# Low words of the expert weights on GpSimd, the experts' column between the one-hot groups, and fp16 one-hots in a graph and mixture-of-experts kernel

## The chip, the cores and the metric

The kernel runs on one core of a Trainium2 chip. Its time is the device time of one execution in microseconds; less is better. All times below are microseconds unless marked ns, and places in the profile are microseconds from the start of the span.

## The reference

```python
xn = _layernorm(x)                                   # x: 2500 x 512
x = x + gnn(xn, src, dst, edge_type)                 # 8 + 8 relation weights, 42500 edges, summed by node, relu
      + mix(xn)                                      # linear attention, 8 heads
x = x + ffn(_layernorm(x))

# ffn, for 8 experts, each row goes to its best 2:
logits = xf @ gate_w + router_gamma
probs = softmax(logits); rw, sel = top_k(probs, 2)
combine = sum(one_hot(sel, 8) * rw[..., None], axis=1)
eo = einsum('nl,eld->end', xf, expert_w) + expert_b[:, None, :]
mod = gam[:, None, None] * eo + bet[:, None, :]
out = einsum('ne,end->nd', combine, mod)
```

All is fp32. The change touches the ffn part alone.

## The kernel before, in words

The 2500 rows are padded to 2560, 20 tiles (NT) of 128. An fp32 product is made from two words of each operand, a high word in fp32r (ScalarE's copy) and a low word, the rest (a subtraction on VectorE): `three` issues high x high, high x low and low x high, so 12 matmuls for a tile of 512 (KC = 4 slices of the contraction). Every engine has its program, and semaphores order them; each engine, and each queue of transfers, takes its program strictly in order.

The graph part and the mixing part run until about 1917. Then comes the ffn part, in four stages.

**Tile loop.** VectorE: `x_part(i)` finishes row tile i (L1343) and takes its statistics (L1346 to L1354 for four tiles), GpSimd makes the power -1/2 of four variances (L559), VectorE's `nb_part` a bias of them, ScalarE's `zf` normalises into G (L719), TensorE transposes (L935), ScalarE cuts the high word `sph` (L729), VectorE's `t_lo` the low word `spl` (L1363), TensorE makes the gate logits. In the same loop, from tile 8 on, ScalarE copies two high words of the expert weights (`hi_x`, L704) and VectorE makes the two low words belonging to them (`lo_x`, L1338), 24 of 32 in the loop. `lo_x(n)` waits for `w_hi`, which `hi_x(n)` raises, and raises `w_lo`. The weights of eight experts come in eight loads `load_x` on SP's queue: two at the start, five once the last `x_part` has made its tile (`f_x1`), because their place is freed then, and the last when the transposes are done.

**Routing.** VectorE alone, on tiles of at most 160 columns: softmax over 8 logits (L1384 to L1390, the Exp on ScalarE), ranks (L1394 to L1400), running sums, offsets per expert, slots (to L1430). The fourth row of `rt`, `rt[:, 3]`, holds the first tile of each expert.

**One-hots.** The token list is a product: for each of 2 x 20 row tiles `oh_p` (place in the tile of 128, L1436, a slice of the tensor Wraw) is the stationary operand and `oh_t` (number of the expert tile, one of NSL = 47, times the token number, L1438 and L1440, in the tensor tbl) the moving one (L954, 128x47 into bank 6). VectorE makes four at a time in a group, 10 groups, in two buffers; from the third group on it waits until TensorE has read the one before the last. TensorE's 40 matmuls for j = 0 and 40 for j = 1 add up in one bank. VectorE then copies the list as int32 into `toks` (L1445), makes the last eight low words, the weights `cgw` of the two choices (L1449 to L1452), and the column `ecol` that tells TensorE which expert a tile belongs to (seven comparisons L1457 on one partition, each with a wait, then L1458).

**Experts.** GpSimd's queue, having waited for `toks`, gathers the rows of each of the 47 tiles from memory into HS (L566); TensorE waits for `e_col`, transposes (L962), ScalarE and VectorE cut the two words (L744, L1462), and TensorE waits for all 32 `w_lo` before the first product. Then the rows are gathered back and added with their weights.

GpSimd's program around the change, in order: five powers (L559), then waits for the stores of the normalised rows, the wait for `toks`, and the gathers. The plain fp32 one-hots are written as

```python
oh_p = Wraw[:, :, :].rearrange("p a (b c) -> p a b c", c=P)
oh_t = tf[:, 4 * P:4 * P + 8 * NSL].rearrange("p (a b c) -> p a b c", a=2, b=4)
```

Of the kernel before, what the change touches and what calls it, by code (L numbers as in the profile page):

```python
# [5 lines left out]
F32 = mybir.dt.float32  # L6
F32R = mybir.dt.float32r
F16 = mybir.dt.float16
I32 = mybir.dt.int32
ALU = mybir.AluOpType  # L10
# [3 lines left out]
P = 128  # L14
N = 2500
NT = 20
NPAD = NT * P
D = 512
KC = D // P
# [13 lines left out]
NX = 8  # L33
NI = 16
NSL = (2 * NPAD - NX) // P + NX
# [7 lines left out]
SELF, WQ, WK, WV, WO, WX = 16, 17, 18, 19, 20, 21  # L43
# [78 lines left out]
def build(nc, x, src, dst, et, w_all, b_all, gam_col, bet_col, insT, gate, rmod, gamw, betw, out,  # L122
          hh_d, ht_d, xn_d, tab_d):
    with ExitStack() as ctx:
        def sb(name, shape, dt=F32):
            return ctx.enter_context(nc.sbuf_tensor(name, shape, dt))
# [31 lines left out]
        Wraw = sb("Wraw", [P, 2, D])  # L158
# [3 lines left out]
        iotaf = sb("iotaf", [P, P])  # L162
# [32 lines left out]
        tokn = sb("tokn", [P, NT])  # L195
        ecol = sb("ecol", [1, NSL], I32)
        id8 = sb("id8", [P, NX, NX])
        g8 = sb("g8", [NX, 2])
        psb = [ctx.enter_context(nc.psum_tensor(f"ps{i}", [P, D], F32)) for i in range(8)]
# [18 lines left out]
        def raw_x(c, n=1):  # L218
            T, o = (xf[:, :, :, :], 0) if c < 20 else (umf, 20) if c < 28 else (gf4, 28)
            return T[:, c - o:c - o + n, 1, :] if n > 1 else T[:, c - o, 1, :]  # L220

        rt = fts[:, 0:16 * NX].rearrange("p (a b) -> p a b", b=NX)
        cgw = fts[:, 16 * NX:16 * NX + 2 * NT].rearrange("p (a b) -> p a b", a=2)
        oi = fts[:, 16 * NX + 2 * NT:16 * NX + 4 * NT + NSL].bitcast(I32)
        slot, toks = oi[:, 0:2 * NT].rearrange("p (a b) -> p a b", a=2), oi[:, 2 * NT:2 * NT + NSL]

        tf = tbl[:, :, :].rearrange("p a b -> p (a b)").bitcast(F32)
        cT = tf[:, 0:4 * P]
        oh_p = Wraw[:, :, :].rearrange("p a (b c) -> p a b c", c=P)
        oh_t = tf[:, 4 * P:4 * P + 8 * NSL].rearrange("p (a b c) -> p a b c", a=2, b=4)  # L230

        bf = brd[:, :, :].rearrange("p a b -> p (a b)")
        nr = NT * NX
        r_ex, r_c, r_rk, r_m, r_pos, r_tmp = (bf[:, i * nr:(i + 1) * nr] for i in range(6))
# [4 lines left out]
        def by_t(a):  # L239
            return a.rearrange("p (t e) -> p t e", e=NX)  # L240
# [72 lines left out]
        S = sem  # L313
        XO = (0, 4, 5, 1, 2, 3, 6, 7)
# [164 lines left out]
        def _(pool):  # L479
            ch = Chain(pool, "pool_ch")  # L480
# [10 lines left out]
                               pattern=[[1, P]], channel_multiplier=-1)  # L491
# [3 lines left out]
                               pattern=[[-1, P]], channel_multiplier=1).then_inc(S("k_id"), 1)  # L495
# [3 lines left out]
            def power(g):  # L499
# [13 lines left out]
                               base=N - (NT - 1) * P, pattern=[[0, 1]], channel_multiplier=-1)  # L513
            ch(pool.memset(id8[:], 0.0))
            pool.affine_select(out=id8[:], in_=id8[:], compare_op=ALU.not_equal, fill=1.0, base=0,
                               pattern=[[1, NX], [-1, NX]], channel_multiplier=0).then_inc(S("k_tri"), 1)
            pool.iota(tokn[:], pattern=[[P, NT]], base=0, channel_multiplier=1,
                      allow_small_or_imprecise_dtypes=True).then_inc(S("k_tokn"), 1)
            power(2)
            power(3)  # L520
# [36 lines left out]
            for g in range(NT // 4):  # L557
                pool.wait_ge(S("f_ve"), g + 1)
                pool.tensor_tensor(rs[:, 4 * g:4 * g + 4], ve[:, 4 * g:4 * g + 4], mhalf[:, 0:4], ALU.pow).then_inc(S("f_rs"), 1)  # L559

            pool.wait_ge(S("f_st0"), 16 * 3)
            pool.wait_ge(S("f_st1"), 16 * 2)
# [434 lines left out]
        def _(dve):  # L997
            ch = Chain(dve, "dve_ch")
# [230 lines left out]
            for k in range(KC):  # L1229
                a = dve.tensor_scalar(isb[:, k, :], ones[:], isum[:, k:k + 1], None, ALU.mult)  # L1230
# [101 lines left out]
            dve.wait_ge(S("m_y"), NT)  # L1332
            dve.wait_ge(S("st_ad"), NP)

            def lo_x(n):
                c = KC * XO[n // KC] + n % KC
                dve.wait_ge(S("w_hi"), KC * WX + n + 1)
                dve.tensor_tensor(We[:, c, 1, :], raw_x(c), We[:, c, 0, :].bitcast(F32),  # L1338
                                  ALU.subtract).then_inc(S("w_lo"), 1)

            def x_part(i):

                dve.scalar_tensor_tensor(at(i), at(i), 0.0, zmix(i), ALU.max, ALU.add).then_inc(S("f_x1"), 1)  # L1343
                if i % 4:
                    dve.wait_ge(S("f_x1"), i)
                    dve.bn_stats(stn[:, i % 4 - 1, :], at(i - 1))  # L1346
                if i % 4 == 3:
                    dve.wait_ge(S("f_x1"), i + 1)
                    ch(dve.bn_stats(stn[:, 3, :], at(i)))
                    for t in range(i - 3, i + 1):  # L1350
                        a = dve.bn_aggr(mv[:, t, :], stn[:, t % 4, :])
                    ch(a)
                    q = slice(i - 3, i + 1)
                    dve.tensor_scalar(ve[:, q], mv[:, q, 1], EPS, None, ALU.add).then_inc(S("f_ve"), 1)  # L1354

            def nb_part(g):
                q = slice(4 * g, 4 * g + 4)
                dve.wait_ge(S("f_rs"), g + 1)
                dve.scalar_tensor_tensor(nb[:, q], mv[:, q, 0], -1.0, rs[:, q], ALU.mult, ALU.mult).then_inc(S("f_nb"), 1)

            def t_lo(i):
                dve.wait_ge(S("f_hi"), i + 1)
                dve.tensor_tensor(spl[:, i % 2, :], psb[4 + i % 2][:], sph[:, i % 2, :].bitcast(F32),  # L1363
                                  ALU.subtract).then_inc(S("f_lo"), 1)
# [7 lines left out]
            for i in range(NT):  # L1372
                if i % 4 == 0 and 4 <= i <= 12:
                    nb_part(i // 4 + 1)
                if i + 8 < NT:
                    x_part(i + 8)
                t_lo(i)
                if i >= 8:
                    lo_x(2 * (i - 8))
                    lo_x(2 * (i - 8) + 1)  # L1380

            dve.wait_ge(S("f_gl"), NT // 4)
            lg = r_tmp
# [8 lines left out]
            for e in range(NX):  # L1392
                if e:
                    dve.tensor_tensor(r_gt[:, :, e, 0:e], by_t(r_ex)[:, :, 0:e], by_t(r_ex)[:, :, e:e + 1].to_broadcast([P, NT, e]), ALU.is_ge)  # L1394
                a = dve.tensor_tensor(r_gt[:, :, e, e:NX], by_t(r_ex)[:, :, e:NX], by_t(r_ex)[:, :, e:e + 1].to_broadcast([P, NT, NX - e]), ALU.is_gt)
# [21 lines left out]
            for j in range(2):  # L1417
                ch(dve.tensor_scalar(by_e(r_m), rk_et, float(j), None, ALU.is_equal))
                ch(dve.tensor_tensor(r_tmp, r_m, r_pos, ALU.mult))
                ch(dve.tensor_reduce(posf[:, j, :], r_tmp.rearrange("p (e t) -> p t e", e=NX), AX.X, ALU.add))  # L1420

            si, mi, ti = (rt[:, 6 + 3 * i:6 + 3 * i + 3, :].bitcast(I32).rearrange("p a b -> p (a b)") for i in range(3))
            for j in range(2):
                ch(dve.tensor_scalar(si[:, 0:NT], posf[:, j, :], -1.0, float(NSL * P - 1), ALU.add, ALU.min))
                dve.tensor_scalar(mi[:, 0:NT], si[:, 0:NT], P - 1, None, ALU.bitwise_and)
                ch(dve.tensor_scalar(ti[:, 0:NT], si[:, 0:NT], 7, None, ALU.arith_shift_right))
                dve.scalar_tensor_tensor(slot[:, j, :], mi[:, 0:NT], float(NSL), ti[:, 0:NT], ALU.mult, ALU.add).then_inc(S("slot"), 1)
                plo, phi = r_pos[:, 0:NT], r_pos[:, NT:2 * NT]
                dve.tensor_copy(plo, mi[:, 0:NT])
                ch(dve.tensor_copy(phi, ti[:, 0:NT]))  # L1430
                for g in range(NT // 4):
                    m = j * NT // 4 + g
                    t = slice(4 * g, 4 * g + 4)
                    if m >= 2:
                        dve.wait_ge(S("oh_pe"), 4 * (m - 1))
                    dve.tensor_tensor(oh_p[:, m % 2], iotaf[:].unsqueeze(1).to_broadcast([P, 4, P]),  # L1436
                                      plo[:, t].unsqueeze(2).to_broadcast([P, 4, P]), ALU.is_equal)
                    ch(dve.tensor_tensor(oh_t[:, m % 2], iotaf[:, 0:NSL].unsqueeze(1).to_broadcast([P, 4, NSL]),  # L1438
                                         phi[:, t].unsqueeze(2).to_broadcast([P, 4, NSL]), ALU.is_equal))
                    dve.tensor_tensor(oh_t[:, m % 2], oh_t[:, m % 2],  # L1440
                                      tokn[:, t].unsqueeze(2).to_broadcast([P, 4, NSL]), ALU.mult).then_inc(S("oh"), 4)
                if j == 0:
                    dve.wait_ge(S("slot"), 1)
            dve.wait_ge(S("oh_pe"), 2 * NT)
            dve.tensor_copy(toks, psb[6][:, 0:NSL]).then_inc(S("toks"), 1)  # L1445
            for c in range(2 * (NT - 8), NX * KC):
                lo_x(c)

            ch(dve.tensor_tensor(by_t(r_ex), by_t(r_ex), rg[:, NX:2 * NX].unsqueeze(1).to_broadcast([P, NT, NX]), ALU.mult))  # L1449
            for j in range(2):  # L1450
                ch(dve.scalar_tensor_tensor(r_tmp, r_rk, float(j), r_ex, ALU.is_equal, ALU.mult))
                ch(dve.tensor_reduce(cgw[:, j, :], by_t(r_tmp), AX.X, ALU.add))  # L1452

            ec = r_tmp[0:1, 0:NSL]
            ch(dve.memset(ec, 0.0))
            for e in range(1, NX):
                ch(dve.scalar_tensor_tensor(ec, iotaf[0:1, 0:NSL], rt[0:1, 3, e:e + 1], ec, ALU.is_ge, ALU.add))  # L1457
            dve.tensor_scalar(ecol[:], ec, float(KC * 2 * D), None, ALU.mult).then_inc(S("e_col"), 1)  # L1458

            def e_lo(i):  # L1460
                dve.wait_ge(S("e_hi"), i + 1)
# [65 lines left out]
```

## Time and profile before

| | us |
|---|---|
| median of 3 executions | 2248.41 (2247.18 to 2248.95) |
| the profiled execution | 2247.53 |
| its span | 2245.8 |
| TensorE matmul busy | 2079.1 (93%) |
| VectorE busy | 1777.4 (79%) |
| GpSimd busy | 1351.2 (60%) |
| ScalarE busy | 727.6 (32%) |

The profile lists for each engine what it did when. Busy time of matmuls is modelled, since they are pipelined; it says that TensorE had work, not that it ran at its peak. The granted clock is the share of full speed that TensorE had: 1.00 is 2.4 GHz and 0.50 is 1.2 GHz. In the slices of 56 us it is 0.8 or more until 1909 and from 2021 to 2133, and 0.6 between them.

### The profile page before, as it was taken

Reading aid. Unit: us, or ns where it says so; the run is one execution under the profiler, and the core shown is the slowest. Engines: PE = TensorE matmul, PEld = TensorE weight load, DVE = VectorE, ACT = ScalarE, POOL = GpSimd, SP = SyncE. Lnnn points to the kernel's source line nnn. Section 1 sums busy time; section 2 is a strip of 40 time slices with the busy share of each in tenths; the row PEclk is TensorE's granted clock in tenths of the full one; section 3 lists DMA queues with packets and bytes.
Section 4 is the critical chain, followed back from the end, with each engine's and each line's share of the span. In section 5 each row is a group of like instructions: output and inputs, shape, how many; then the busy total and the mean of one; then the engine's idle time right before and its main releaser. Section 6 shows DMA issues by size and latency. Waiting matters only on the chain.

```text
span 2245.8 us, 29995 instructions
## 1 busy us (share of the span) xinstructions
PE 2079.1 (93%) x9624; PEld 1604.2 (71%) x9624; DVE 1777.4 (79%) x3576; ACT 727.6 (32%) x1022; POOL 1351.2 (60%) x1198
## 2 busy tenths in 40 slices
PE   6999899999999999999999789999899999559985
PEld 4878777777778888888888556666677777447861
DVE  5698988998888888887888778777889997784447
ACT  3200000000013333333333356656666665431110
POOL 1007777777627777777777677777777772002325
PEclk9999999999999999999999899999999999669995
DMA  5523322222137777778777867666667764334547
GB/s 206 181 104 124 106 91 91 86 90 77 50 95 230 243 247 245 222 250 241 245 230 242 225 206 234 210 212 199 208 188 214 215 206 103 140 124 151 163 147 244
DMA packets 175663, 397.79 MB, mean 177 GB/s; under 512 B 35710, under 2 KB 36094, under 8 KB 175508
## 3 DMA queue, kind: packets, MB, share of 16 engines
q0 software_dynamic: 77216, 218.64, 34.5%
q1 hardware_dynamic: 98292, 177.22, 22.3%
q8 instruction: 80, 1.31, 0.2%
q14 instruction: 75, 0.61, 0.1%
HBM read 283.21 MB, written 112.53 MB: 176 GB/s over the span
## 4 chain that ended last, share of the span: by engine, by line
PE 81%; DVE 13%; issue 2%; DMA 2%; ACT 1%; POOL 1%; DVEq 1%; SPq 0%; ACTq 0%; POOLq 0%
PE ps L750 18%; PE ps L752 18%; PE ps L751 17%; PE ps L780 7%; PE ps L781 7%; PE ps L772 5%; DVE Gr L1146 1%; DVE HS L1137 1%; DVE G L1069 1%; PE ps L806 1%; PE ps L888 1%; PE ps L962 1%; PE ps L835 1%; PE ps L856 1%; DVE G L1070 1%
## 5 line engine op out<-in xcount | busy, mean ns | idle before, releaser
L750 PE MATMUL ps<-Wh,xTh 128*128 128x512 f32 x1600 | 650.3, 406 | 15.7 <-DVE Wl L342 9.8
L752 PE MATMUL ps<-Wh,xTl 128*128 128x512 f32 x1600 | 630.6, 394 | 0.0
L751 PE MATMUL ps<-Wl,xTh 128*128 128x512 f32 x1600 | 629.6, 393 | 0.0
L553 POOL DMA_INDIRECT G<-h_heads,tbl x366 | 460.7, 1259 | 208.2 <-issue 120.4
L528 POOL DMA_INDIRECT table_scratch<-msg x333 | 330.8, 993 | 221.0 <-DVE msg L1076 119.7
L597 ACT ACTIVATE spp<-G 128x1024 fp32r<-128x1024 f32 x232 | 245.3, 1059 | 417.2 <-PE ps L781 213.4
L750 PEld LDWEIGHTS ps<-Wh,xTh 128*128 128x128 f32 x1600 | 303.5, 190 | 93.2 <-DVE Wl L342 10.7
L752 PEld LDWEIGHTS ps<-Wh,xTl 128*128 128x128 f32 x1600 | 303.1, 189 | 66.8
L751 PEld LDWEIGHTS ps<-Wl,xTh 128*128 128x128 f32 x1600 | 303.9, 190 | 60.9
L1137 DVE TENSOR_TENSOR HS<-ps,brd 128x512 f32<-128x512 f32 x320 | 220.3, 688 | 156.0 <-PE ps L752 146.1
L1152 DVE TENSOR_TENSOR acc<-ps,acc 128x512 f32 x372 | 254.4, 684 | 102.6 <-PE ps L781 93.9
L553 POOL DMA_INDIRECT G<-h_tails,tbl x210 | 251.0, 1195 | 76.0 <-issue 58.2
L1146 DVE TENSOR_TENSOR Gr<-G,spp 128x1024 fp32r<-128x1024 f32 x232 | 282.6, 1218 | 11.0 <-ACT spp L597 10.8
L780 PE MATMUL ps<-spp,ohr 128*128 128x512 f32 x548 | 225.3, 411 | 29.6 <-DVE Gr L1146 20.2
L553 POOL DMA_INDIRECT xb<-h_tails,tbl x162 | 197.5, 1219 | 59.0 <-issue 44.8
L338 ACT ACTIVATE Wh<-Wraw 128x512 fp32r<-128x512 f32 x80 | 49.7, 624 | 563.9 <-DMA Wraw<-in_w_all 444.6
L781 PE MATMUL ps<-Gr,ohr 128*128 128x512 f32 x464 | 184.0, 397 | 0.0
L780 PEld LDWEIGHTS ps<-spp,ohr 128*128 128x128 f32 x548 | 103.9, 190 | 69.1 <-DVE Gr L1146 31.6
L566 POOL DMA_INDIRECT HS<-xn_scratch,fts x47 | 45.3, 963 | 153.8 <-PE ps L962 98.3
L772 PE MATMUL ps<-G 128*128 128x372 f16 x666 | 121.1, 322 | 0.0
L1143 DVE TENSOR_TENSOR ohr<-iotaf,tbl 128x256 fp32r<-128x256 f32 x274 | 115.1, 420 | 0.0
L1090 DVE TENSOR_SCALAR G<-G 128x128 f16<-128x128 f16 x333 | 110.2, 331 | 0.0
(284 smaller groups left out, 3124.8 us busy)
## 6 DMA issues: line engine op xcount, KB each, us to landing
h_heads<-HS SPq DMA_DIRECT2D x160, 256.0 KB, 2.0
h_tails<-HS SPq DMA_DIRECT2D x160, 256.0 KB, 3.6
Wraw<-in_w_all SPq DMA_DIRECT2D x84, 256.0 KB, 4.0
xb<-xn_scratch SPq DMA_DIRECT2D x60, 256.0 KB, 3.9
h_heads<-Wraw SPq DMA_DIRECT2D x47, 256.0 KB, 2.0
xb<-in_betw SPq DMA_DIRECT2D x32, 256.0 KB, 3.8
G<-h_heads,tbl POOLq DMA_INDIRECT x366, 4.5
table_scratch<-msg POOLq DMA_INDIRECT x333
```

The lines of the kernel that those rows point to most:

```text
L528: pool.indirect_dma_start(out=tab_d, out_offset=bass.IndirectOffsetOnAxis(ap=adr[:, c:c + 1], axis=0), in_=pay[:, c, :], in_offset=None).t ...
L553: pool.indirect_dma_start(out=raw(st)[:, j, :], out_offset=None, in_=hh_d if st < SH else ht_d, in_offset=bass.IndirectOffsetOnAxis(ap=tbl ...
L597: act.activation(high(st), raw(st), ACT.Copy).then_inc(S("st_hi"), 1)
L750: a = pe.matmul(ps, lh(k), rh(k), start=first and k == 0, stop=False)
L751: a = pe.matmul(ps, lh(k), rl(k), start=False, stop=False)
L752: a = pe.matmul(ps, ll(k), rh(k), start=False, stop=k == KC - 1)
L772: a = pe.matmul(psb[5 + j][:, 0:TH], so_p[:, c % SO, j, :], so_t[:, c % SO, :], start=c == 0, stop=c == EC - 1)
L780: pe.matmul(ps, hot(st)[:, j, :], high(st)[:, j, :], start=j == 0, stop=False)
L781: a = pe.matmul(ps, hot(st)[:, j, :], low(st)[:, j, :], start=False, stop=j == 1)
L1137: dve.tensor_tensor(to, psb[i % HB][:], brd[:, q % 2, :], ALU.add).then_inc(S("h_ev"), 1)
L1146: dve.tensor_tensor(low(st), raw(st), high(st).bitcast(F32), ALU.subtract).then_inc(S("st_lo"), 1)
L1152: dve.tensor_tensor(acc[:, bass.ds(col, D)], pair_bank(st)[:], acc[:, bass.ds(col, D)], ALU.add).then_inc(S("st_ad"), 1)
```

## The change

Three things are done. The subtraction `lo_x` goes from VectorE to GpSimd: all 32 stand in GpSimd's program between the last power and the wait for the stores. The column `ecol` is made between the one-hot groups, one instruction behind each of groups 0 to 8, with a semaphore `e_cnt` in place of the chained waits; VectorE waits for `e_col` before it goes on behind the token list, since that reuses `r_tmp`. And both one-hots are written as fp16, their comparisons still from fp32 inputs. For the token numbers to be exact in fp16, 1280 (NPAD // 2) is subtracted from `tokn` at its making and added again where the list is copied.

```diff
-        oh_p = Wraw[:, :, :].rearrange("p a (b c) -> p a b c", c=P)
-        oh_t = tf[:, 4 * P:4 * P + 8 * NSL].rearrange("p (a b c) -> p a b c", a=2, b=4)
+        oh_p = Wraw[:, :, :].rearrange("p a b -> p (a b)")[:, 0:4 * P].bitcast(F16).rearrange("p (a b c) -> p a b c", a=2, b=4)
+        oh_t = tf[:, 4 * P:4 * P + 4 * NSL].bitcast(F16).rearrange("p (a b c) -> p a b c", a=2, b=4)
...
-            pool.iota(tokn[:], pattern=[[P, NT]], base=0, channel_multiplier=1,
+            pool.iota(tokn[:], pattern=[[P, NT]], base=-(NPAD // 2), channel_multiplier=1,
...
                 pool.tensor_tensor(rs[:, 4 * g:4 * g + 4], ve[:, 4 * g:4 * g + 4], mhalf[:, 0:4], ALU.pow).then_inc(S("f_rs"), 1)
+
+            for n in range(NX * KC):
+                c = KC * XO[n // KC] + n % KC
+                pool.wait_ge(S("w_hi"), KC * WX + n + 1)
+                pool.tensor_tensor(We[:, c, 1, :], raw_x(c), We[:, c, 0, :].bitcast(F32),
+                                   ALU.subtract).then_inc(S("w_lo"), 1)
...
-            def lo_x(n):
-                c = KC * XO[n // KC] + n % KC
-                dve.wait_ge(S("w_hi"), KC * WX + n + 1)
-                dve.tensor_tensor(We[:, c, 1, :], raw_x(c), We[:, c, 0, :].bitcast(F32),
-                                  ALU.subtract).then_inc(S("w_lo"), 1)
...
                 t_lo(i)
-                if i >= 8:
-                    lo_x(2 * (i - 8))
-                    lo_x(2 * (i - 8) + 1)
...
+            ec = r_tmp[0:1, 0:NSL]
+
+            def expert_of_tile(m):
+                if m == 0:
+                    dve.memset(ec, 0.0).then_inc(S("e_cnt"), 1)
+                elif m < NX:
+                    dve.wait_ge(S("e_cnt"), m)
+                    dve.scalar_tensor_tensor(ec, iotaf[0:1, 0:NSL], rt[0:1, 3, m:m + 1], ec, ALU.is_ge, ALU.add).then_inc(S("e_cnt"), 1)
+                elif m == NX:
+                    dve.wait_ge(S("e_cnt"), NX)
+                    dve.tensor_scalar(ecol[:], ec, float(KC * 2 * D), None, ALU.mult).then_inc(S("e_col"), 1)
...
                                       tokn[:, t].unsqueeze(2).to_broadcast([P, 4, NSL]), ALU.mult).then_inc(S("oh"), 4)
+                    expert_of_tile(m)
...
-            dve.tensor_copy(toks, psb[6][:, 0:NSL]).then_inc(S("toks"), 1)
-            for c in range(2 * (NT - 8), NX * KC):
-                lo_x(c)
-
+            dve.tensor_scalar(toks, psb[6][:, 0:NSL], float(NPAD // 2), None, ALU.add).then_inc(S("toks"), 1)
+            dve.wait_ge(S("e_col"), 1)
...
-            ec = r_tmp[0:1, 0:NSL]
-            ch(dve.memset(ec, 0.0))
-            for e in range(1, NX):
-                ch(dve.scalar_tensor_tensor(ec, iotaf[0:1, 0:NSL], rt[0:1, 3, e:e + 1], ec, ALU.is_ge, ALU.add))
-            dve.tensor_scalar(ecol[:], ec, float(KC * 2 * D), None, ALU.mult).then_inc(S("e_col"), 1)
```

## Rows read from the trace of the kernel before

**Rows 1.** Windows: busy us and instructions of each engine, granted clock, DMA share, GB/s.

```profile
core 0: us, PE busy (x) PEld busy (x) DVE busy (x) ACT busy (x) POOL busy (x), PEclk, DMA share, GB/s
1850.00:1900.00 50.00, 49.71 (x261) 39.15 (x260) 42.10 (x68) 29.84 (x48) 18.50 (x16) 1.00 0.52 118
...
1980.00:1990.00 10.00, 1.45 (x8) 1.26 (x8) 8.36 (x33) 4.65 (x10) 0.00 (x0) 0.52 0.34 105
...
2050.00:2100.00 50.00, 50.00 (x251) 41.27 (x250) 21.31 (x31) 8.97 (x15) 14.60 (x16) 1.00 0.55 166
```

**Rows 2.** Chain that ended last, 1840 to 2060: start, us, what.

```profile
1957.34 5.41 DMA UM<-in_w_all
...
1979.47 0.59 ACT HS L710
...
2004.57 8.85 PE ps L954 x40
2013.65 4.86 DVE We L1338 x8
...
2022.63 1.13 PE ps L962 x4
```

**Rows 3.** Timeline of VectorE: start, us, line, operation, tiles, count, idle before it.

```profile
1956.63 0.68 DVE L1343 SCALAR_TENSOR_TENSOR acc<-acc,xb 128x512 f32<-128x512 f32 x1
...
1977.81 0.68 DVE L1363 TENSOR_TENSOR spl<-ps,sph 128x512 fp32r<-128x512 f32 x1
...
1980.57 0.32 DVE L1384 TENSOR_TENSOR brd<-ps,rg 128x160 f32<-128x160 f32 x1 [0.88 <-PE ps L927]
...
1994.00 0.69 DVE L1436 TENSOR_TENSOR Wraw<-iotaf,brd 128x512 f32<-128x512 f32 x1
...
2013.44 0.21 DVE L1445 CAST fts<-ps 128x47 int32<-128x47 f32 x1 [2.03 <-PE ps L954]
...
2020.36 2.00 DVE L1457 SCALAR_TENSOR_TENSOR brd<-iotaf,fts,brd 1x47 f32<-1x47 f32 x7
```

**Rows 4.** Timeline of ScalarE, its walk over tiles 12 to 19.

```profile
1962.77 1.15 ACT L704 ACTIVATE We<-UM 128x512 fp32r<-128x512 f32 x2 [4.05 <-DMA UM<-in_w_all]
...
1976.71 0.57 ACT L729 ACTIVATE sph<-ps 128x512 fp32r<-128x512 f32 x1
```

**Rows 5.** Line L772, the sort stage's fp16 weight loads: ns min/median/max.

```profile
L772 PEld LDWEIGHTS ps<-G x666: 94/98/102, 301.9 to 653.2; 128*128 128x128 f16 x167
```

**Rows 6.** Waits, 1990 to 2030: us in total, times, longest.

```profile
DVE Wraw L1436 <- PE ps L954: 2.7, 6, 0.7
```

**Rows 7.** Timeline of TensorE, the first expert matmul.

```profile
2025.24 0.79 PE L750 MATMUL ps<-We,sph 128*128 x1 [0.64 <-DVE spl L1462]
```

**Rows 8.** Timeline of GpSimd: the last power, the first and the third gather.

```profile
1959.20 1.01 POOL L559 TENSOR_TENSOR rs<-ve,mhalf 128x4 f32<-128x4 f32 x1 [11.08 <-DVE ve L1354]
2014.43 1.30 POOL L566 DMA_INDIRECT HS<-xn_scratch,fts  x1 [54.22 <-DVE fts L1445]
...
2017.78 0.95 POOL L566 DMA_INDIRECT HS<-xn_scratch,fts  x1 [0.30 <-issue]
```

**Rows 9.** Line L566, the gathers of the expert tiles.

```profile
DMA to landing us min/median/max: 3.4/3.6/4.6
```

**Rows 10.** Lines of GpSimd: busy us, mean ns, idle before.

```profile
L484 POOL MEMSET acc<- 64x512 f32 x1 | 0.5, 519 | 0.1
...
L490 POOL TENSOR_SCALAR_AFFINE_SELECT ltri<-ltri 128x128 f32<-128x128 f32 x1 | 0.3, 292 | 0.1
...
L512 POOL TENSOR_SCALAR_AFFINE_SELECT vbias<-vbias 128x1 f32<-128x1 f32 x1 | 0.2, 186 | 0.1
```

**Rows 11.** Timelines of GpSimd and of VectorE near 1294.

```profile
1294.05 1.76 POOL L553 DMA_INDIRECT xb<-h_tails,tbl  x1 [0.30 <-issue]
...
1293.77 1.22 DVE L1146 TENSOR_TENSOR Gr<-G,xTh 128x1024 fp32r<-128x1024 f32 x1
1294.91 0.68 DVE L1152 TENSOR_TENSOR acc<-ps,acc 128x512 f32 x1
```

**Rows 12.** Timeline of all engines, 606 to 608.

```profile
606.78 0.39 DVE L1091 TENSOR_SCALAR G<-G 128x128 f16<-128x128 f16 x1
...
606.87 3.59 POOL L536 TENSOR_TENSOR rs<-ve,mhalf 128x20 f32<-128x20 f32 x1
```

## The prediction

> **What bounds the kernel now.** The windows view of the last third [rows 1] shows where the change lies: until 1900 us TensorE works nearly all the time, then for some 110 us it doesn't; VectorE does most, and between 1980 and 1990 us TensorE is busy for 1.45 of 10 us at a granted clock of 0.52, nearly all of it at the lower of its two levels. In the expert tiles TensorE is full again. So what the change touches can count in one stretch, 1917 to 2025 us, and there only along the chain that ends last [rows 2]. That chain goes through four stations. (a) The x_part of the last tile, whose end lets the five weight loads start: the load into UM is issued at 1957.34 and takes 5.41 us. (b) ScalarE's walk over tiles 12 to 19, then gate_out at 1979.47. (c) The routing arithmetic on VectorE, and the one-hots with TensorE's matmuls. (d) After the token list, eight low words on VectorE (4.86 us), the weights' column, the list of experts, and only then the expert tiles at 2022.63.
>
> **Part 1: the low words leave VectorE, before routing.** In the tile loop three pairs of them stand ahead of the last x_part (pairs of i = 8, 9, 10; one word takes 4.86 / 8 = 0.61 us, [rows 2]), 3.6 us in all. Without them ScalarE's own work for tiles 9 to 11 sets the pace, and I place the last x_part at 1953.1 where it was at 1956.63 [rows 3]: 3.5 us earlier. The loads and ScalarE's copy at 1962.77 [rows 4] shift with it. From there ScalarE is the slower engine (13.9 us from 1962.77 to the last sph at 1976.71, [rows 4]), and that stays. At its end the last spl began at 1977.81, 0.5 us after sph was complete, because two low words stood in front. So routing starts 3.5 + 0.5 = **4.0 us earlier**, near 1976.6 for L1384, which was at 1980.57 [rows 3].
>
> **Part 2: one-hots.** VectorE's two instructions per group keep their duration: iotaf, the slots and tokn stay fp32, and an instruction with fp32 inputs and fp16 output has no row that says it gets faster. What changes is TensorE's side. L954 now takes 8.85 us for 40 matmuls, 0.22 us each [rows 2]; a fp16 weight load of the sort stage, of the same 128x128, takes 98 ns [rows 5]. The fp16 matmul has only 47 columns, so I take the weight load as its pace: 0.10 to 0.11 us, and 0.22 if nothing is won. With it TensorE needs 0.45 us per group of four, VectorE about 1.33, so VectorE's six waits for TensorE, 2.7 us [rows 6], go away, and the wait of 2.03 us ahead of the token list [rows 3] falls to about 0.65: 4.1 us less. Between the groups come the nine small instructions for the experts' column. With a wait after each they take 2.00 us for seven [rows 3]; behind unrelated work only their issue counts, about 0.11 us each (from the small instructions of the routing, whose starts lie 0.08 to 0.13 apart), 1.0 us in all, and their semaphore is long up. Sum **3.1 us earlier**; 0 if fp16 wins nothing, since TensorE would then hide the small ones too. The added 1280 costs nothing: it replaces a cast of 0.21 us.
>
> **Part 3: behind the token list.** From the list (2013.44) to the first expert matmul (2025.24, [rows 7]) it was 11.8 us. Now the eight low words and the column are gone from there, and the gather is the last to come: it starts 0.99 us after the list [rows 3, 8], lands 3.6 us later [rows 9], and from transpose to matmul it was 2.6 us (2022.63 to 2025.24). That makes 7.2 us, or 8.2 with the longest landing, 4.6. I take 7.5: **4.3 us earlier**. The four cgw instructions still stand behind the list, 1.8 us, under the gather. The first gather took 1.30 us beside the low words, the third 0.95 [rows 8]; I leave that out.
>
> All that VectorE gives up is worth 4.0 + 3.1 + 4.3 = 11.4 us.
>
> **Part 4: what GpSimd takes on.** Thirty-two subtractions of 128x512, queued behind its last power (L559) and ahead of the gathers. The power ended at 1960.2 [rows 8]; by part 1 it ends 3.5 us earlier, at 1956.7. No row shows a wide two-input instruction on GpSimd. Below: one stream of elements. The memset of 512 takes 519 ns, the select of 128 columns 292 and of one column 186 [rows 10]: 0.19 us plus 0.83 ns an element, so 0.62 us. If the two inputs are read one after the other, 0.19 + 2 x 0.43 = 1.04; if the write isn't overlapped either, 1.47. The farthest row is the power itself: 1.01 us for 4 elements [rows 8], 3.59 for 20 [rows 12], 161 ns an element, 82 us per subtraction. It computes a power element by element and the others stream, so I keep that to a few chances in a hundred. I take 1.1, the two reads and a short gap.
>
> Is it hidden? At 1.1 us and no disturbance they end at 1956.7 + 35 = 1992, while the token list comes near 2006, and ScalarE, which feeds them, makes a pair every 2.2 us. So by time alone the queue is free for the gathers, up to about 1.5 us each.
>
> But the two engines get in each other's way. A gather of POOL, whose shortest takes 0.95 us, takes 1.76 when it starts at 1294.05, and L1146 of VectorE, with two SBUF inputs, streams from 1293.77 to 1294.91, when the next starts [rows 11]. The excess of 0.81 us is what was left of it, 0.86. The opposite direction shows faintly: when the power at 606.87 reads its 20 elements, the instruction L1091 of VectorE takes 0.39 us [rows 12] where its neighbours take 0.31, and those after it are not slowed in the power's other 3.2 us. So the hold covers the reading. A power reads 20 elements in a moment; a subtraction reads 1024 for most of its time.
>
> The Trainium skill (SBUF — State Buffer, "Who interferes with whom") says that a VectorE instruction with two SBUF inputs and a GpSimd instruction that reads SBUF exclude each other, the later one waiting for the whole of the other. By it the sum is the one below; if only the direction seen at 1294 held, it would be 11.4 us less.
>
> **The price of it.** Until routing VectorE does only spl, which has one input in PSUM. At the first routing instruction with two SBUF inputs (1977.4, some 0.8 after L1384) GpSimd has done 20.7 / 1.1 = 18.8 subtractions; 13.2 are left. The routing instructions are small: 48 of them lie in the 13.4 us between L1384 and L1436 [rows 3]. Without the nine that read PSUM or reduce, 39 can be held, 0.34 us apart. A subtraction gets in between any two of them, as the gather at 2014.43 got in between two low words: its 1.30 us are 0.35 over the third's, which is what was left of the word that ran [rows 8]. So each remaining subtraction costs VectorE 1.1 less the 0.35 that it has elsewhere to go: 13.2 x 0.75 = **9.9 us later**, all on the chain. GpSimd is through before the one-hots, and nothing more is late.
>
> **Sum.** -11.4 + 9.9 = -1.5 us. The profiled execution took 2247.53 us (span 2245.8 and 1.7 around it), so 2246.0 for one like it; the median is 0.9 higher, so **2246.9 us**. By the duration of one subtraction, (32 - 20.7 / c) x (c - 0.35) - 11.4: at 1.04 it gives -3, at 1.16 zero, at 1.47 +8.7. At 0.62 ScalarE's feed leaves eight of them behind, 8 x 0.27 = 2.2, so -9.2.
>
> The Trainium skill (GPSIMD Engine Reference, "Elementwise — side-by-side cycle accounting") gives 4497 ns for a tensor_tensor of 2048 fp32 elements where VectorE takes 2293; by that ratio on the 0.61 us of a low word, an estimate, a subtraction is 1.19 us and the sum +0.8; no row here shows one.
>
> **Rivals.**
> 1. GpSimd's reads don't hold VectorE up at all. For it: beside the power of 3.59 us VectorE lost only 0.1 [rows 12]. Against: that power reads 20 elements, and [rows 11] has a hold of full length in the other direction. Then the whole 11.4 us is kept: 2237.0. Chance 0.13.
> 2. They do so in part (a hold shorter than the instruction, or several VectorE instructions slipping through before one subtraction), or the subtraction is nearer 0.8 us. With half the price, 5.0: 2242.0. Nothing in the rows excludes it. Chance 0.22.
> 3. The other side: the subtraction takes 1.3 us or more, because reads and write follow one another or the conversion to fp32r costs. It is the same hold, dearer and longer, and decides from c = 1.32, where the sum passes +4.5; at 1.47 the time is 2257. Chance 0.15, with 0.02 of it for far longer ones, which would also make the gathers late.
> 4. The fp16 matmul is no faster: 3.1 us are lost of the gain, 2250.0. The weight loads of [rows 5] speak against it. Chance 0.05.
>
> The forecast itself, c of 1.0 to 1.3 with the hold, has 0.45; its own range is 2244 to 2252. TensorE's clock adds to it either way: the stretch starts at the lower level and ends at the upper [rows 1]; 512 columns are 0.43 us at 1.2 GHz and 0.21 at 2.4, so that six expert matmuls more or fewer before it rises are 1.3 us.
>
> **Numbers.** About 0.2%, 4.5 us, is what a measurement of this kernel can tell from no change. Faster by more than that: rivals 1 and 2, and little of the forecast: 0.36. Slower: rival 3 and a little: 0.16. Within: 0.48. Range 2237 to 2254: it reaches down to rival 1 and up over half of rival 3.
>
> **What would show it.** In the profile of the changed kernel: L1384 near 1976.6; 32 subtractions on POOL, from 1956.7, 1.1 us apart; the routing stretch L1384 to L1436 grown from 13.4 to 23 us, with single small instructions of about 1 us; L954 matmuls in short groups with no wait of VectorE for them; 7.5 us from the list to the first expert matmul. Wrong would be: routing still 13.4 us (rival 1), subtractions over 1.3 us (rival 3), a last x_part not earlier, or a gather waiting for GpSimd's own subtractions.

## The result and the profile after

The changed kernel is slower: 2256.12 us (median of 11, 2250.65 to 2257.81) against 2247.83 for the kernel before (median of 11, 2243.64 to 2251.56). The ratio is 1.0029, 95% interval 1.002 to 1.0039. Forecast were 2246.9 and "no change", with a range up to 2254; the measured time lies above it, on the side of the third rival, whose reason (a subtraction of 1.3 us or more) is at most a part of it. The profiled execution took 2254.32, its span is 2252.6 against 2245.8.

Line numbers differ in the changed kernel: L1383 is the softmax subtraction (L1386 before), L1391 and L1392 are the comparisons of the ranks (L1394, L1395), L1445 is the one-hot L1436, L1455 the token list L1445, L564 the subtraction on GpSimd.

The windows of the changed kernel answer to [rows 1]:

```profile
core 0: us, PE busy (x) PEld busy (x) DVE busy (x) ACT busy (x) POOL busy (x), PEclk, DMA share, GB/s
1980.00:1990.00 10.00, 0.00 (x0) 0.00 (x0) 9.49 (x5) 2.63 (x6) 8.85 (x8) 0.50 0.17 66
1990.00:2000.00 10.00, 0.00 (x0) 0.00 (x0) 9.96 (x16) 1.86 (x4) 8.38 (x7) 0.50 0.00 0
```

Between 1980 and 1990 VectorE is busy for 9.49 us with five instructions, where it had 33 in the same stretch of before. The busy share doesn't show that as a loss: an instruction that is held, kept waiting while it already counts as running, counts as busy. The timelines of VectorE and of GpSimd in the changed kernel, beside each other, show by whom (they answer to [rows 3, 8]):

```profile
1977.61 0.32 DVE L1381 TENSOR_TENSOR brd<-ps,rg 128x160 f32<-128x160 f32 x1 [2.06 <-PE ps L933]
1977.96 0.32 DVE L1382 TENSOR_REDUCE brd<-brd 128x20 f32<-128x160 f32 x1
1978.32 9.02 DVE L1383 TENSOR_TENSOR brd<-brd 128x160 f32<-128x160 f32 x1
...
1988.40 1.34 DVE L1387 TENSOR_TENSOR brd<-brd 128x160 f32<-128x160 f32 x1
1989.78 1.28 DVE L1392 TENSOR_TENSOR tbl<-brd 128x160 f32<-128x160 f32 x1
1990.98 1.25 DVE L1391 TENSOR_TENSOR tbl<-brd 128x20 f32<-128x20 f32 x1
...
1997.16 1.34 DVE L1392 TENSOR_TENSOR tbl<-brd 128x100 f32<-128x100 f32 x1
1998.43 0.23 DVE L1391 TENSOR_TENSOR tbl<-brd 128x80 f32<-128x80 f32 x1
...
2008.21 0.69 DVE L1445 TENSOR_TENSOR Wraw<-iotaf,brd 128x512 f16<-128x512 f32 x1
...
2024.12 0.21 DVE L1455 TENSOR_SCALAR fts<-ps 128x47 int32<-128x47 f32 x1 [0.44 <-PE ps L960]
```

```profile
1956.60 1.01 POOL L559 TENSOR_TENSOR rs<-ve,mhalf 128x4 f32<-128x4 f32 x1 [8.77 <-DVE ve L1354]
1957.57 9.93 POOL L564 TENSOR_TENSOR We<-xf,We 128x512 fp32r<-128x512 f32 x8
1967.44 5.00 POOL L564 TENSOR_TENSOR We<-UM,We 128x512 fp32r<-128x512 f32 x4
1972.38 14.77 POOL L564 TENSOR_TENSOR We<-xf,We 128x512 fp32r<-128x512 f32 x12
1988.30 5.10 POOL L564 TENSOR_TENSOR We<-UM,We 128x512 fp32r<-128x512 f32 x4 [1.15 <-ACT We L710]
1993.36 5.03 POOL L564 TENSOR_TENSOR We<-G,We 128x512 fp32r<-128x512 f32 x4
2025.12 1.02 POOL L572 DMA_INDIRECT HS<-xn_scratch,fts  x1 [26.73 <-DVE fts L1455]
```

One VectorE instruction of 0.32 us lasts 9.02. It starts at 1978.32 and ends 0.2 us after GpSimd has run dry at 1987.15, that is, has no subtraction left that it may start; seven subtractions that began after it went ahead of it. Eight more VectorE instructions then last 1.2 to 1.4 us, one for each subtraction of GpSimd's second stretch. When that is over, at 1998.4, the next comparison takes 0.23 again. ScalarE shows why GpSimd ran dry at all:

```profile
1976.52 0.59 ACT L716 ACTIVATE HS<-ps 8x512 f32<-8x512 f32 x1 [0.65 <-PE ps L758]
1987.37 0.34 ACT L743 ACTIVATE brd<-brd 128x160 f32<-128x160 f32 x1 [10.26 <-DVE brd L1383]
1987.61 2.17 ACT L710 ACTIVATE We<-UM 128x512 fp32r<-128x512 f32 x4
```

Its Exp waits 10.26 us for the held subtraction, and the last eight high words stand behind the Exp. So GpSimd itself came to wait, 1.15 us, for copies that stood behind the instruction it held. How long the hold would have lasted with more words ready isn't shown.

The ffn part can be put in stages from the timelines. All times are from the start of the ffn part, the copy into br (L1367, at 1917.05 before and at 1916.77 after), so that what differs ahead of it stays out. Routing is from its first instruction to the first one-hot; one-hots go to the token list; then to the first expert matmul; the rest to the end of the span.

| us | ffn start | start to routing | routing | one-hots | list to matmul | rest | sum of the five |
|---|---|---|---|---|---|---|---|
| before | 1917.05 | 63.52 | 13.43 | 19.44 | 11.80 | 220.56 | 328.75 |
| after | 1916.77 | 60.84 | 30.60 | 15.91 | 7.08 | 221.40 | 335.83 |
| difference | -0.28 | -2.68 | +17.17 | -3.53 | -4.72 | +0.84 | +7.08 |

The rows of each kernel's span add up: 7.08 - 0.28 = 6.8 us. Three of the stages went as the edits meant them to, 10.9 us in all; routing took 17.2 us more.

### The profile page after: what moved, and what is told of

The parts are those of the page before. It is cut to its first block, busy times and chain, and to the rows that moved or that the text cites. A ratio compares the mean times of both kernels' runs of the same rounds, so it can differ in the third digit from the quotient of the medians.

```text
span 2252.6 us, 29916 instructions
## 1 busy us (share of the span) xinstructions
PE 2070.1 (92%) x9584; PEld 1591.8 (71%) x9584; DVE 1776.3 (79%) x3544; ACT 727.9 (32%) x1022; POOL 1390.1 (62%) x1230
## 4 chain that ended last, share of the span: by engine, by line
PE 79%; DVE 14%; DMA 3%; issue 2%; ACT 1%; POOL 1%; DVEq 1%; SPq 0%; ACTq 0%; POOLq 0%
PE ps L756 18%; PE ps L758 17%; PE ps L757 17%; PE ps L786 7%; PE ps L787 7%; PE ps L778 4%; DVE Gr L1152 1%; DVE HS L1143 1%; PE ps L812 1%; PE ps L894 1%; PE ps L968 1%; DVE G L1075 1%; PE ps L841 1%; DMA Wraw<-in_w_all 1%; PE ps L862 1%
```

## The experiments

Ten kernels were run. This is the stage table for all of them, each from its profiled execution. The start of the ffn part wanders by 10 us between profiles, in code that none of them touches; for a few microseconds the stages say more than the totals. Each stage is read from one execution, but a stage that two kernels have in common agrees well: routing without GpSimd's subtractions, memsets or copies beside it took 13.42 to 13.45 us in six profiles. The ratios are of medians of several executions.

| us | ffn start | start to routing | routing | one-hots | list to matmul | rest | sum |
|---|---|---|---|---|---|---|---|
| e1_words_on_vector | 1916.56 | 63.49 | 13.43 | 15.91 | 7.66 | 220.15 | 320.64 |
| e2_words_only | 1915.38 | 59.77 | 30.74 | 19.45 | 7.19 | 221.17 | 338.32 |
| e3_own_wait | 1915.88 | 59.88 | 28.51 | 15.91 | 7.20 | 220.32 | 331.82 |
| e4_touch | 1917.79 | 60.02 | 28.42 | 15.91 | 7.27 | 220.89 | 332.51 |
| e5_late_words | 1915.39 | 60.23 | 13.42 | 15.91 | 8.85 | 222.40 | 320.81 |
| e6_memsets_beside | 1914.55 | 63.61 | 16.69 | 15.91 | 7.59 | 220.25 | 324.05 |
| e7_copies_beside | 1923.83 | 63.61 | 21.10 | 15.91 | 7.59 | 220.66 | 328.87 |
| e8_column_only | 1916.31 | 63.40 | 13.44 | 19.61 | 7.63 | 220.81 | 324.89 |
| e9_sixteen_on_gpsimd | 1919.48 | 59.87 | 13.43 | 15.91 | 12.51 | 221.30 | 323.02 |
| e10_weights_later | 1924.79 | 60.23 | 13.45 | 15.91 | 7.52 | 220.00 | 317.11 |

### e1_words_on_vector

```diff
-            for n in range(NX * KC):                      # GpSimd
-                ...
-                pool.tensor_tensor(We[:, c, 1, :], raw_x(c), We[:, c, 0, :].bitcast(F32), ALU.subtract)
...
                 t_lo(i)                                   # VectorE
+                if i >= 8:
+                    lo_x(2 * (i - 8))
+                    lo_x(2 * (i - 8) + 1)
...
+            for c in range(2 * (NT - 8), NX * KC):        # behind the token list
+                lo_x(c)
```

> The changed kernel with the 32 low words back on VectorE where they were (24 in the tile loop, 8 behind the token list); fp16 one-hots and the column between the groups stay. Theory: all of the loss is the words on GpSimd. Then routing (first instruction to first one-hot) is 13.4 us again and not 30.6, the one-hot stretch 15.9, the way from the list to the first expert matmul about 7.5 (the eight words lie under the gather), the kernel 7 to 8 us faster than before and some 14 faster than the changed one. Rival: the fp16 one-hots or the column cost something; then it is within 3 us of before.

2238.89 us against 2247.76, ratio 0.9963 (0.995 to 0.9976): 8 to 9 us faster than before. Routing is 13.43 us, to the hundredth that of before. So the two other edits are worth their 8 us, and the words on GpSimd cost all of that and more. The eight low words behind the list cost little under the gather: 7.66 us to the first matmul with them, 7.08 without. TensorE's timeline in this kernel shows that it waits for the gathers, not for VectorE, and GpSimd issues the first two of them in 1.30 and 1.44 us beside the low words, where they took 1.02 and 0.95 in the changed kernel:

```profile
2014.27 1.09 PE L962 MATMUL ps<-ident,HS 128*128 128x128 f32 x4 [4.91 <-DMA HS<-xn_scratch,fts]
2016.07 1.09 PE L962 MATMUL ps<-ident,HS 128*128 128x128 f32 x4 [0.71 <-DMA HS<-xn_scratch,fts]
2017.05 0.79 PE L750 MATMUL ps<-We,sph 128*128 x1
```

### e2_words_only

The kernel before, with the words on GpSimd as in the change and nothing else.

```diff
+            for n in range(NX * KC):                      # GpSimd, behind the powers
+                c = KC * XO[n // KC] + n % KC
+                pool.wait_ge(S("w_hi"), KC * WX + n + 1)
+                pool.tensor_tensor(We[:, c, 1, :], raw_x(c), We[:, c, 0, :].bitcast(F32),
+                                   ALU.subtract).then_inc(S("w_lo"), 1)
...
-                if i >= 8:                                # VectorE, and its eight behind the list
-                    lo_x(2 * (i - 8))
-                    lo_x(2 * (i - 8) + 1)
...
```

> The kernel before with only the low words moved to GpSimd; fp32 one-hots, column behind the list. Theory: routing starts 3 us earlier and takes 30.6 us as in the changed kernel, 17.2 more, and the way from list to first expert matmul is 7.1 us and not 11.8; sum +9 to +10 us against before. Rival: routing is lengthened less without the other two edits; then under +6.

2255.24 against 2247.76, ratio 1.0042 (1.0026 to 1.0058), by the stages +9.6. The hold doesn't need the other edits: routing is 30.74 us, and its first instruction with two SBUF inputs lasts 9.12:

```profile
1975.86 9.12 DVE L1383 TENSOR_TENSOR brd<-brd 128x160 f32<-128x160 f32 x1
```

### e3_own_wait

```diff
                 pool.wait_ge(S("w_hi"), KC * WX + n + 1)
+                pool.wait_ge(S("w_lo"), KC * WX + n)
                 pool.tensor_tensor(We[:, c, 1, :], raw_x(c), We[:, c, 0, :].bitcast(F32),
```

> The changed kernel; each subtraction on GpSimd waits for the completion of the one before it. Theory that a long unbroken run on GpSimd never lets the interface go (its parts run out of step), so that one VectorE instruction waited 9.02 us for seven subtractions: with a gap after each, no VectorE instruction is held over 1.4 us, routing takes about 27 us and not 30.6, the kernel is 3 to 4 us faster than the changed one though the run itself is a little slower. Rival theory that GpSimd simply goes first as long as it has work: the 9 us hold stays, and the time is that of the changed kernel or more.

2250.49 against 2247.76, ratio 1.0013 (1.0004 to 1.0021): about 3.5 us better than the changed kernel for one more wait. VectorE's timeline in this kernel, and one stretch of GpSimd's:

```profile
1976.47 0.55 DVE L1384 TENSOR_TENSOR brd<-brd 128x160 f32<-128x160 f32 x1
...
1978.47 1.38 DVE L1393 TENSOR_TENSOR tbl<-brd 128x160 f32<-128x160 f32 x1
1979.78 0.18 DVE L1392 TENSOR_TENSOR tbl<-brd 128x20 f32<-128x20 f32 x1
1979.88 1.37 DVE L1393 TENSOR_TENSOR tbl<-brd 128x140 f32<-128x140 f32 x1
```

```profile
1972.74 16.79 POOL L565 TENSOR_TENSOR We<-xf,We 128x512 fp32r<-128x512 f32 x12
```

The subtraction that lasted 9.02 us lasts 0.55. Among the comparisons two go for each of GpSimd's now, and none that is held lasts over 1.4 us. The rival, that GpSimd goes first as long as it has work, is refuted. The saving on the hold was 2.1 us of routing (30.60 to 28.51) and not the 3.6 expected, since GpSimd's 32 subtractions now lie 1.41 us apart and not 1.235: some 17 of them, not 15, were left when the first instruction with two SBUF inputs came.

### e4_touch

```diff
                 t_lo(i)
+                if i >= 12:
+                    dve.tensor_tensor(cnt[:, i:i + 1], mhalf[:, i:i + 1], mhalf[:, i:i + 1], ALU.mult)
```

> The changed kernel with one VectorE instruction of a single column and two SBUF inputs behind each of the last eight spl of the tile loop, where VectorE waits for ScalarE anyway. Theory of the unbroken run: the touches break the run, the last of them 2 to 3 us before routing, so the softmax subtraction L1383 is held for at most 1.4 us; the first touch may wait long, the following 1.3 each, mostly hidden; 2 to 4 us faster than the changed kernel. Rival theory, GpSimd goes first as long as it has work: one touch waits until GpSimd runs dry, spl are late and the kernel is slower than the changed one.

2250.32 against 2247.76, ratio 1.0007 (0.9995 to 1.0019). GpSimd's program is that of the changed kernel, instruction for instruction; VectorE has eight more instructions, and the kernel is faster than the changed one, by 3.3 us in the stages. VectorE's timeline:

```profile
1975.66 0.59 DVE L1379 TENSOR_TENSOR cnt<-mhalf 128x1 f32<-128x1 f32 x1
1977.81 0.32 DVE L1383 TENSOR_TENSOR brd<-ps,rg 128x160 f32<-128x160 f32 x1 [1.56 <-PE ps L933]
1978.17 0.32 DVE L1384 TENSOR_REDUCE brd<-brd 128x20 f32<-128x160 f32 x1
1978.52 0.35 DVE L1385 TENSOR_TENSOR brd<-brd 128x160 f32<-128x160 f32 x1
...
1980.30 1.28 DVE L1394 TENSOR_TENSOR tbl<-brd 128x160 f32<-128x160 f32 x1
```

A touch lasts 0.35 to 0.88 us, and the softmax subtraction, 2.9 us behind the last of them, 0.35. So it isn't the length of GpSimd's queue that matters, and not its priority: what was held for 9 us came upon a run of some 16 subtractions in which no VectorE instruction with two SBUF inputs had come between. How long such a run must be isn't shown, nor what goes on inside GpSimd in it; that its parts run out of step, so that one or the other always holds the interface (the path by which both engines read SBUF), fits both experiments and was not tested by itself.

### e6_memsets_beside and e7_copies_beside

Both are e1_words_on_vector with extra work on GpSimd from the start of routing, each instruction waiting for the one before; the extra work has no use. Each was executed once (2240.37 and 2254.50 us, the second with a ffn part that began 7 us later than in e1), so only the stages are read.

```diff
+            pool.wait_ge(S("f_gl"), NT // 4)
+            for n in range(8):
+                ch(pool.memset(msg[:, 0:4 * D], 0))
```

> e1_words_on_vector, and on GpSimd eight memsets of 2048 columns of a free tensor, one after another, from the start of routing (some 14 us of writing without reading); they are extra work. Theory that the interface is held through reads: VectorE's instructions with two SBUF inputs run as in e1, 0.2 to 0.5 us each, and only those with one input and both ports (tensor_scalar, casts) may wait; routing 13.4 to 16 us. Rival, any GpSimd work slows VectorE: routing grows by 8 us or more and the fifteen comparisons are held one by one.

```diff
+            pool.wait_ge(S("f_gl"), NT // 4)
+            for n in range(12):
+                ch(pool.tensor_copy(msg[:, 2 * D:4 * D].bitcast(F32), acc[:, 0:2 * D]))
```

> As e6_memsets_beside with twelve copies of 1024 columns from SBUF to SBUF in place of the memsets, each one read and one write of about 1.05 us. Theory of the reads: each copy holds one VectorE instruction, 12 x 0.7 = 8 us, routing about 22 us. Rival, only an instruction with two inputs on GpSimd holds: routing 13.4 us.

Routing took 16.69 us beside the memsets, which lasted 14.84 (up to 16 were expected), and 21.10 beside the copies, which lasted 13.48 (about 22 were expected). VectorE's timeline beside the memsets:

```profile
1980.87 0.19 DVE L1397 TENSOR_TENSOR tbl<-brd 128x20 f32<-128x20 f32 x1
1980.98 0.30 DVE L1398 TENSOR_TENSOR tbl<-brd 128x140 f32<-128x140 f32 x1
...
1984.67 1.00 DVE L1402 TENSOR_SCALAR brd<-brd 128x160 f32<-128x160 f32 x1
...
1987.55 1.78 DVE L1413 CAST fts<-fts 128x8 f32<-128x8 int32 x1
```

and beside the copies:

```profile
1991.91 1.05 DVE L1397 TENSOR_TENSOR tbl<-brd 128x20 f32<-128x20 f32 x1
1992.88 0.29 DVE L1398 TENSOR_TENSOR tbl<-brd 128x140 f32<-128x140 f32 x1
1993.09 1.03 DVE L1397 TENSOR_TENSOR tbl<-brd 128x40 f32<-128x40 f32 x1
```

GpSimd's writing leaves a VectorE instruction with two SBUF inputs alone (0.19 and 0.30 us, as without it), and holds single-input ones from SBUF to SBUF, a tensor_scalar for 1.00 and a cast of eight columns for 1.78. Its reading, with one input as with two, holds the two-input ones. That refutes e7's rival, by which only a GpSimd instruction with two inputs holds. The price of the copies, 7.7 us for twelve of 1.08, is 0.64 each; 1.08 less the 0.35 of the prediction would be 0.73.

The Trainium skill (SBUF — State Buffer, "Who interferes with whom") has both halves of this: a two-input VectorE instruction contends with a GpSimd instruction that reads SBUF, not with one that only writes. The traces agree: 0.19 and 0.30 us beside the memsets, 1.05 beside a copy. For VectorE's two-port modes the Trainium skill says in the same section that whoever issues first has the shared pair of ports for its whole instruction and the other blocks; in the changed kernel an instruction with two SBUF inputs was blocked for seven of GpSimd's.

### e8_column_only

```diff
+                    expert_of_tile(m)                     # between the one-hot groups, one-hots in fp32
...
-            ch(dve.memset(ec, 0.0))                       # behind the token list
-            for e in range(1, NX):
-                ch(dve.scalar_tensor_tensor(ec, iotaf[0:1, 0:NSL], rt[0:1, 3, e:e + 1], ec, ALU.is_ge, ALU.add))
...
```

> The kernel before with the experts' column made between the one-hot groups and nothing else. Theory: TensorE bounds the fp32 one-hots, so the nine small instructions lie in VectorE's waits and the stretch stays at 19.4 us; behind the list 2.3 us go, of which the gather leaves 2: 1.5 to 2.5 us faster than before. The other 6 us of e1 are then from fp16 and from the eight words lying under the gather. Rival: the column was hidden behind the gather anyway and nothing changes.

2243.04 against 2248.44, ratio 0.9981 (0.9971 to 0.999). The small instructions cost 0.2 us in the one-hots, and 4.2 us go behind the list (11.80 to 7.63), twice what I expected. In the kernel before, TensorE transposed the gathered rows only after it had waited for the column. Now it transposes from 2017.49 on, beside VectorE's low words, so the transposes also come off the path and not the 2.3 us of comparisons alone. The fp16 one-hots are the rest of e1: 19.61 to 15.91, 3.7 us.

### e9_sixteen_on_gpsimd

```diff
-            for n in range(NX * KC):                      # GpSimd
+            for n in range(16):
...
+            dve.wait_ge(S("w_lo"), KC * WX + 16)          # VectorE, behind the token list
+            for c in range(16, NX * KC):
+                lo_x(c)
```

> The changed kernel with only the first sixteen low words on GpSimd, which fit in before routing (1957.6 plus 16 x 1.235 is 1977.4), and the other sixteen on VectorE behind the token list. Theory that only the overlap with routing costs: routing starts 3 us earlier as in the changed kernel and takes 13.4 to 14.5 us, one-hots 15.9, and sixteen words and the choice weights behind the list are 11.5 us, so that the first expert matmul comes about 12.5 us behind it; sum -3 +0.5 -3.5 +0.7 = 4 to 6 us faster than before. Rival: work of GpSimd anywhere ahead slows routing; then no faster than before.

2242.70 against 2249.53, ratio 0.9972 (0.9962 to 0.9983). GpSimd's timeline, and VectorE's at routing:

```profile
1959.34 9.91 POOL L564 TENSOR_TENSOR We<-xf,We 128x512 fp32r<-128x512 f32 x8
1969.19 5.00 POOL L564 TENSOR_TENSOR We<-UM,We 128x512 fp32r<-128x512 f32 x4
1974.13 5.00 POOL L564 TENSOR_TENSOR We<-xf,We 128x512 fp32r<-128x512 f32 x4
```

```profile
1979.35 0.32 DVE L1387 TENSOR_TENSOR brd<-ps,rg 128x160 f32<-128x160 f32 x1 [2.06 <-PE ps L933]
...
1980.06 0.32 DVE L1389 TENSOR_TENSOR brd<-brd 128x160 f32<-128x160 f32 x1
```

The sixteenth ends at 1979.1, a moment before routing begins, and routing is 13.43 us. Where the same instruction lies beside VectorE's spl, which has one input in PSUM, it costs nothing (an spl takes 0.69 us there, 0.68 in the kernel before). One other instruction lies there, L1365 on four columns (L1359 before), and it is held once, 1.23 us for 0.15; that isn't seen in the start of routing (59.87 us, and 60.23 in e5, where VectorE makes the words). Beside routing a subtraction costs about a microsecond (15.0 us for the 15 left in e4). Sixteen words on VectorE behind the list make that stage 12.51 us, 5.4 more than with none (7.08) and 4.9 more than with the eight of e1 (7.66).

### e5_late_words and e10_weights_later

The trace of e1 showed VectorE waiting in the last tiles. These two put the words there, on VectorE.

```diff
+        WORDS = (0,) * 12 + (1, 6, 9, 11, 13, 15, 17, 19, 22)
...
-                if i >= 8:
-                    lo_x(2 * (i - 8))
-                    lo_x(2 * (i - 8) + 1)
+                for n in range(WORDS[i], WORDS[i + 1]):
+                    lo_x(n)
...
-            for c in range(2 * (NT - 8), NX * KC):
+            for c in range(WORDS[NT], NX * KC):
```

> e1_words_on_vector with the low words later in the tile loop: none before the last x_part, then 1, 5, 3 and 2 behind the spl of tiles 11, 12, 13 and 14, two behind each of the next four, three behind the last, 22 in all, and 10 behind the token list. Theory: the loads start 3 us earlier as in the changed kernel and VectorE's waits of the loop take the words in; routing starts 2 to 3 us earlier than in e1, the two words more behind the list cost 1.2: 1 to 2 us faster than e1, some 10 faster than before. Rival: the words make spl late in the last tiles, and it is not faster than e1.

2237.91 against 2248.44, ratio 0.9962 (0.9948 to 0.9975). By the stages routing starts 3.3 us earlier than in e1, the ten words cost 1.2 us behind the list, both as expected, and the first expert matmul is 2.1 us earlier. But the rest was 2.2 us longer in this profile, and the ratio is that of e1: a gain over e1 is not shown.

```diff
             e_lo(0)
             for i in range(NSL):
                 if i + 1 < NSL:
                     e_lo(i + 1)
+                if i == 0:
+                    choice_weights()                      # were behind the token list
                 e_copy(i)
```

> e5_late_words with the four instructions of the choice weights moved from behind the list to behind the second spl of the experts. Theory: VectorE is what the first expert matmul waits for in e5 (8.85 us behind the list, spl last), and these cost 1.4 of it; now about 7.4 and the kernel 1 to 1.5 us faster than e5. Rival: the gather is next at once and it gains under 0.5.

List to matmul is 7.52 us (7.4 expected) and the sum of the stages 317.1, the least of all, 11.6 under before; 2.4 us of its lead over e5 lie in the rest, where no edit was made. The times are 2240.82 against 2249.53, ratio 0.996 (0.9945 to 0.9975): faster than the kernel before and the changed one, but not separable from e1 and e5, so the 1 to 1.5 us over e5 are shown in the one stage only. The profiled execution began the ffn part 8 us later than theirs.

## Why the prediction was wrong

**Start of routing, -4.0.** Right in kind, measured -2.7 here and -3.5 to -3.8 in e2, e3, e4 and e9. The last x_part came at 1954.02 where I had placed it at 1953.1, and the load into UM began at 1954.73: VectorE still waited for ScalarE ahead of it, 0.95 us.

**One-hots, -3.1.** Measured -3.5, with no wait of VectorE for TensorE between the groups. Rival 4, fp16 not faster, falls.

**Behind the list, -4.3.** Measured -4.7: the first matmul comes 7.08 us behind the list, where I took 7.5 and worked out 7.2. The three gains add up to 10.9 us for the 11.4 forecast; part of that closeness is luck, as the first was 1.3 us too high and the other two 0.4 too low each.

**TensorE's clock.** The lower level held until the eleventh expert matmul, at 2035.6, and before until the seventh, at 2028.0. Four matmuls more at 0.43 us and not 0.21 are 0.9; the rest was 0.84 us longer. Inside what I gave it.

**The price on GpSimd, +9.9: this is the step that failed.** Measured +17.2. It had three factors.

1. The duration. I took 1.1 us, two reads and a short gap. The line of the subtraction in the changed kernel:

```profile
L564 POOL TENSOR_TENSOR We<-xf,We x20: 1265/1295/1317, 1957.6 to 1985.9; 128x512 fp32r<-128x512 f32 x20
```

Eight lie in 9.93 us, so 1.235 from start to start. The Trainium skill (GPSIMD Engine Reference, "Elementwise — side-by-side cycle accounting") gave 1.19 as an estimate by its ratio; the trace is 4% above it, and the page was the nearer of the two. With 1.235 and the start at 1957.6, 15.2 are left at the first two-input instruction, and the step's own product becomes 15.2 x 0.885 = 13.5 us. That alone brings the sum from -1.5 to +2.

2. The share that a subtraction has elsewhere to go. I put 0.35 us, the mean spacing of routing's instructions. But most of those held are comparisons of the ranks, 0.16 apart. With the run broken, in e4, 15.0 us were lost for 15.3 subtractions left, so each had only 0.25 us elsewhere.

3. "A subtraction gets in between any two of them" was right, and its reverse was not. I took for granted that a VectorE instruction also gets in between any two subtractions. [rows 8] shows a gather getting in between low words, and the trace of before had no long run on GpSimd from which the reverse could be read. One instruction waited 9.02 us for seven. Against the broken run that is 2.2 us more (17.2 against 15.0); it isn't 8, because those seven were then out of the way of what came later, and would have cost about 7 us one at a time.

So of the 7.3 us missed, 3.6 are duration, about 1.5 the share and 2.2 the unbroken run. The first is worked out from the duration alone; the other two lean on the 15.0 us of e4, one profile. Rival 3 named the duration too, but from 1.32 us on, and the subtraction has 1.235. Rival 1 is wrong (e3, e4 and e7: reads hold), rival 2 too (a subtraction far above 0.8 us, and nothing slipped through before one in the change; two instructions went for each in e3, where GpSimd pauses). Where the prediction says that with the one direction alone the sum would be 11.4 us less, that is against the kernel before; against its own sum it is 9.9 less.

The range was too narrow above. I had let it end halfway to rival 3, and had no case in which the hold itself was worse than one at a time.

## What to carry to other kernels

Before work goes to GpSimd, list what VectorE does in those microseconds. Beside VectorE's `spl`, with one input in PSUM, the subtractions were free. Beside instructions with two SBUF inputs each one that read SBUF cost VectorE most of its own length: about 1.0 of 1.24 us for a subtraction, 0.64 of 1.08 for a copy. A small instruction is held as long as a large one: a comparison of 20 columns took 1.25 us for 0.19. An idle engine's queue isn't free room if it shares an interface with the engine on the path; here there was room in VectorE's own waits, a few tiles later (e5, whose routing starts 3.3 us earlier than e1's). Look also at what feeds the idle engine from behind the held instruction: the copies behind the Exp made GpSimd wait for an instruction that it was itself holding.

## What the runs showed of the hardware that I had not expected

- A long run on GpSimd of subtractions that read SBUF kept a two-input VectorE instruction out for 9.02 us, until GpSimd ran dry (9.12 in e2). A gap after each (e3) or a short VectorE access every 2 us (e4) ended that: 0.55 and 0.35 us.
- A wide subtraction to fp32r on GpSimd is 1.24 us for 512 columns where VectorE needs 0.61; a copy of 1024 columns is 1.08; a memset of 2048 is 1.80.
- Beside GpSimd's memsets a cast of eight columns took 1.78 us, and a two-input instruction of 160 columns its usual 0.3.
- The ffn part began anywhere from 1914.6 to 1924.8, though the code ahead of it is common to all kernels; the stages were read from its start for that reason.
